# Graph layer and experts: the tiles of h all ahead of the count loop, and new orders of three engines' queues

**Profile.** The page is one execution under the profiler, slowest core; times in us unless marked ns, Lnnn a source line. Parts: engine busy times, 40 slices in busy tenths (PEclk is TensorE's granted clock), DMA queues, the critical chain, the costliest instruction groups (busy, mean ns, idle before and its releaser), DMA issues.

```text
span 767.2 us, 10781 instructions
## 1 busy us (share of the span) xinstructions
PE 699.3 (91%) x3555; PEld 538.0 (70%) x3555; DVE 480.1 (63%) x959; ACT 269.7 (35%) x381; POOL 101.3 (13%) x83
## 2 busy tenths in 40 slices
PE   3876999979999994499999999999999999999993
PEld 1533545568988884387887887887878787888882
DVE  6778878814326787475468468477778685365442
ACT  5465112223421226042144244245555552141121
POOL 3000000000000000212121122122222232111111
PEclk9988999989999997599999999999999999999997
DMA  6000001000006623612291491676675842242111
GB/s 239 1 1 0 0 1 56 0 3 1 1 0 225 243 83 114 266 28 35 69 375 28 129 338 27 202 252 242 211 266 188 306 147 41 51 169 43 28 28 28
DMA packets 22969, 85.64 MB, mean 112 GB/s; under 512 B 4458, under 2 KB 4714, under 8 KB 15760
## 3 DMA queue, kind: packets, MB, share of 16 engines
q1 hardware_dynamic: 17216, 71.62, 24.8%
q0 software_dynamic: 5712, 13.48, 9.2%
HBM read 72.85 MB, written 12.24 MB: 111 GB/s over the span
## 4 chain that ended last, share of the span: by engine, by line
PE 79%; DVE 9%; ACT 5%; issue 4%; DMA 1%; DVEq 0%; POOL 0%; ACTq 0%; SPq 0%; POOLq 0%
PE ps L1337 41%; PE ps L575 8%; PE ps L613 6%; PE ps L648 6%; PE ps L480 6%; PE ps L1317 5%; DVE wlo L1442 5%; PE ps L633 4%; ACT whi L1391 2%; PE ps L462 1%; DMA xg<-expert_inputs,next_i 1%; DVE ysb L1430 1%; DVE a L1457 1%; ACT xnT L707 1%; ACT apart L697 1%
## 5 line engine op out<-in xcount | busy, mean ns | idle before, releaser
L1337 PE MATMUL ps<-whi,xlo 128*128 128x512 f32 x384 | 106.2, 398 | 0.0
L1337 PE MATMUL ps<-whi,xhi 128*128 128x512 f32 x384 | 104.1, 393 | 0.7 <-ACT xhi L1386 0.7
L1442 DVE TENSOR_TENSOR wlo<-raw,whi 128x2048 fp32r<-128x2048 f32 x45 | 101.6, 2285 | 2.8 <-ACT whi L1391 2.8
L1337 PE MATMUL ps<-wlo,xhi 128*128 128x512 f32 x384 | 103.3, 391 | 0.0
L1399 ACT ACTIVATE ahi<-ps 128x512 fp32r<-128x512 f32 x48 | 28.8, 599 | 167.0 <-PE ps L1317 167.0
L1337 PEld LDWEIGHTS ps<-whi,xhi 128*128 128x128 f32 x384 | 72.5, 189 | 16.7 <-ACT xhi L1386 1.1
L1337 PEld LDWEIGHTS ps<-wlo,xhi 128*128 128x128 f32 x384 | 72.4, 189 | 15.6
L1337 PEld LDWEIGHTS ps<-whi,xlo 128*128 128x128 f32 x384 | 70.9, 190 | 13.8
L1277 POOL DMA_INDIRECT xg<-expert_inputs,next_i x26 | 40.9, 1572 | 277.7 <-DVE next_i L1437 258.9
L1391 ACT ACTIVATE whi<-raw 128x2048 fp32r<-128x2048 f32 x42 | 77.2, 1906 | 0.0
L1000 DVE TENSOR_SCALAR hot<-iota,key 128x640 bf16<-128x640 f16 x208 | 66.7, 381 | 16.2 <-PE ps L575 12.1
(11 more groups left out here) (206 smaller groups left out, 901.3 us busy)
## 6 DMA issues: line engine op xcount, KB each, us to landing
raw<-in_wall SPq DMA_DIRECT2D x48, 1024.0 KB, 6.0
bias<-in_fc1b SPq DMA_DIRECT2D x8, 1024.0 KB, 7.9
xres<-in_x SPq DMA_DIRECT2D x3, 768.0 KB, 6.4
expert_inputs<-xn SPq DMA_DIRECT2D x9, 256.0 KB, 2.1
out<-xres SPq DMA_DIRECT2D x9, 256.0 KB
Wg<-in_W SPq DMA_DIRECT2D x2, 1024.0 KB, 7.9
bias<-in_fc2b SPq DMA_DIRECT2D x8, 256.0 KB, 8.9
xg<-expert_inputs,next_i POOLq DMA_INDIRECT x26, 5.3
```

The source lines that it names most:

```text
L1337: mm = pe.matmul(o, l[:, k, :], w(e, c)[:, k, :], start=start and n == 0, stop=stop and n == len(steps) - 1)
L1442: v.tensor_tensor(wlo_flat(place(e, c)), loaded(e, c), whi_flat(place(e, c)), ALU.subtract)\
```

**Starting point.**

| what | value |
| --- | --- |
| time, median of 3 | 766.72 us (765.62 to 767.67) |
| the profiled execution's own time | 768.93 us |
| its span | 767.2 us |
| mean granted clock of TensorE | 0.963 |
| count loop's first matmul to the last copy of counts | 69.3 to 154.1 us of the span |
| TensorE busy | 699.3 us (91%) |
| VectorE busy | 480.1 us (63%) |
| ScalarE busy | 269.7 us (35%) |
| GpSimd busy | 101.3 us (13%) |

**Task.**

```python
# x: [1250, 512], 20000 edges src -> dst (sorted by dst), and a self-loop for each node
def gcn_conv(x, row, col, W, b, n):
    h = x @ W
    deg = segment_sum(ones, col, n)
    dis = where(deg > 0, rsqrt(deg), 0)
    return segment_sum(h[row] * (dis[row] * dis[col])[:, None], col, n) + b

def gnn(x, W1, b1, W2, b2):
    return gcn_conv(relu(gcn_conv(x, W1, b1)), W2, b2)

x = x + gnn(layernorm(x), W1, b1, W2, b2)
x = x + moe(layernorm(x))   # 8 experts, top 2, silu-gated, hidden 1024
```

**Change tried.** All ten tiles of h are made ahead of the count loop, with the last two in banks 6 and 7; the loop keeps only the blocks. The degrees' second part comes before the search for the groups that each block uses, and tile t+1 is in part transposed ahead of tile t's product. The queues of TensorE, ScalarE and VectorE get new orders. ScalarE copies the upper parts of tiles 6 to 9 just ahead of the loop, and VectorE takes the lower parts of those tiles after blocks 1 to 4. GpSimd makes the source places of the last 32 groups, so VectorE makes 56 in four parts and not 88 in five; ScalarE still makes 72. ScalarE's table for the square root is loaded at its start. The diff, with the declaration of one semaphore left out:

```diff
--- before.py
+++ after.py
@@ -43,9 +43,9 @@
 PER = P // DB
 DEG_PART = 80
 ACT_HOT = 72
+POOL_HOT = 32
 ACT_BATCH = 8
-DVE_PARTS = 5
-PE_EARLY = 7
+DVE_PARTS = 4
 KD = D // P
 EX = 8
 TOP = 2
@@ -346,7 +347,7 @@
 
 
     LG_BANKS = (1, 0, 2)
-    H_BANKS = (2, 3, 4, 5, 2, 3, 4, 5, 4, 5)
+    H_BANKS = (2, 3, 4, 5, 2, 3, 4, 5, 6, 7)
     GROUPS = [(0, 512), (512, 1024), (1024, NP)]
     bank = lambda i: ps[:, i, :]
     flat = ps[:, :, :].rearrange("p b n -> p (b n)")
@@ -447,6 +448,11 @@
         step(pool.iota(pad_row[:, :], pattern=[[0, 1]], base=N + 1, channel_multiplier=1,
                        allow_small_or_imprecise_dtypes=True))
 
+        pool.wait_ge(key_made, 1)
+        for q in range(ET - POOL_HOT, ET):
+            f = pool.tensor_scalar(stat_s[:, q, :], iota[:, 0:P], nslo[:, q:q + 1], 0.0, ALU.add, ALU.is_equal)
+        f.then_inc(stat_pool, 1)
+
     @program("tensor")
     def _(pe):
 
@@ -468,21 +474,16 @@
                 pe.wait_ge(xnT_made, t - 1)
             transposes(t, xn[:, t % 2, :], bank(6 + t % 2)).then_inc(xnT_ps, 1)
 
-        def h_quarter(t, k):
-            if k == 0:
-                if t == 0:
-                    pe.wait_ge(w1_in, 16)
-                pe.wait_ge(xnT_made, t + 1)
-                free = [s for s in range(t) if H_BANKS[s] == H_BANKS[t]]
-                if free:
-                    pe.wait_ge(hhi_made, free[-1] + 1)
-                    pe.wait_ge(hlo_made, free[-1] + 1)
-            return pe.matmul(bank(H_BANKS[t]), xnT[:, t % 2, k, :], Wg[:, k, :],
-                             start=(k == 0), stop=(k == KD - 1))
-
         def h_tile(t):
+            if t == 0:
+                pe.wait_ge(w1_in, 16)
+            pe.wait_ge(xnT_made, t + 1)
+            free = [s for s in range(t) if H_BANKS[s] == H_BANKS[t]]
+            if free:
+                pe.wait_ge(hhi_made, free[-1] + 1)
+                pe.wait_ge(hlo_made, free[-1] + 1)
             for k in range(KD):
-                mm = h_quarter(t, k)
+                mm = pe.matmul(bank(H_BANKS[t]), xnT[:, t % 2, k, :], Wg[:, k, :], start=(k == 0), stop=(k == KD - 1))
             mm.then_inc(h_ps, 1)
 
         def degrees(part, a, b):
@@ -499,16 +500,11 @@
         pe.transpose(bank(1)[0:ET - P, P:2 * P], dst_f[:, P:ET], ident[:, :]).then_inc(dstT_ps, 1)
 
         turn_x(0)
+        turn_x(1)
         h_tile(0)
-        turn_x(1)
-        h_tile(1)
         degrees(0, 0, DEG_PART)
         turn_x(2)
-        h_tile(2)
-        pe.wait_ge(used_made, 1)
-        pe.transpose(bank(1)[0:2 * NB, 0:P], used[:, 0, 1:3, :].rearrange("p q b -> p (q b)"), ident[:, :])
-        pe.transpose(bank(1)[0:2 * NB, P:ET], used[0:ET - P, 1, 1:3, :].rearrange("p q b -> p (q b)"),
-                     ident[0:ET - P, 0:ET - P]).then_inc(usedT_ps, 1)
+        h_tile(1)
         degrees(1, DEG_PART, ET).then_inc(deg_ps, 1)
 
 
@@ -519,20 +515,32 @@
             mm = pe.matmul(bank(0)[:, ND:ND + NT], sel[:, P - DB - r * DB:2 * P - DB - r * DB], by_row[:, r, :],
                            start=(r == 0), stop=(r == PER - 1))
         mm.then_inc(spread_ps, 1)
+        h_tile(2)
         turn_x(3)
         h_tile(3)
+        turn_x(4)
+        turn_x(5)
+        h_tile(4)
+        pe.wait_ge(used_made, 1)
+        pe.transpose(bank(1)[0:2 * NB, 0:P], used[:, 0, 1:3, :].rearrange("p q b -> p (q b)"), ident[:, :])
+        pe.transpose(bank(1)[0:2 * NB, P:ET], used[0:ET - P, 1, 1:3, :].rearrange("p q b -> p (q b)"),
+                     ident[0:ET - P, 0:ET - P]).then_inc(usedT_ps, 1)
+        turn_x(6)
+        h_tile(5)
         pe.wait_ge(lim_made, 1)
         pe.matmul(bank(1)[0:1, 0:2 * NB], lim[:, :], ident[0:2 * NB, 0:2 * NB], start=True, stop=True)\
           .then_inc(limT_ps, 1)
+        turn_x(7)
+        h_tile(6)
         pe.wait_ge(dis_made, 1)
         pe.wait_ge(ranges_made, 1)
         pe.matmul(bank(1)[0:1, 0:1], many_b[:, :], ones_b[:, 0:1], start=True, stop=True)\
           .then_inc(many_summed, 1)
-        for t in range(4, PE_EARLY):
-            turn_x(t)
-            h_tile(t)
-        for t in (PE_EARLY, PE_EARLY + 1):
-            turn_x(t)
+        turn_x(8)
+        h_tile(7)
+        turn_x(9)
+        h_tile(8)
+        h_tile(9)
 
 
         n_hot = pe.alloc_register("pe_hot")
@@ -541,8 +549,7 @@
         pe.wait_ge(many_found, 1)
         pe.wait_ge(stat_act, ACT_HOT // ACT_BATCH)
         pe.wait_ge(stat_dve, DVE_PARTS)
-        pe.wait_ge(hhi_made, 2)
-        pe.wait_ge(hlo_made, 2)
+        pe.wait_ge(stat_pool, 1)
         pe.wait_ge(pool_made, 18)
         for j in range(EG):
             pe.sem_inc(hot_free[j], 1)
@@ -554,8 +561,9 @@
 
             left, right = bank(2 * (b % 2)), bank(2 * (b % 2) + 1)
             if b == 1:
-                pe.wait_ge(hhi_made, PE_EARLY - 1)
-                pe.wait_ge(hlo_made, PE_EARLY - 1)
+
+                pe.wait_ge(hhi_made, 6)
+                pe.wait_ge(hlo_made, 6)
             if b >= 2:
                 pe.wait_ge(ct_made, b - 1)
             t, r = b * B // P, b % (P // B)
@@ -579,14 +587,6 @@
             pe.matmul(left[:, 0:1], eye_b[:, :], zero_b[:, :], start=False, stop=True, skip_group_check=True)
             pe.matmul(right[:, 0:1], eye_b[:, :], zero_b[:, :], start=False, stop=True,
                       skip_group_check=True).then_inc(counts_ps, 1)
-            late = PE_EARLY + b // 2
-            if late < NT:
-                for k in range(KD // 2):
-                    mm = h_quarter(late, KD // 2 * (b % 2) + k)
-                if b % 2 == 1:
-                    mm.then_inc(h_ps, 1)
-                elif late + 2 < NT:
-                    turn_x(late + 2)
 
         large = pe.value_load(many_i[0:1, 0:1], min_val=0, max_val=1)
 
@@ -712,11 +712,12 @@
             act.activation(hhi[:, t, :], bank(H_BANKS[t]), ACT.Copy, scale=dis[:, t:t + 1])\
                .then_inc(hhi_made, 1)
 
+        act.preload_act_table(ACT.Sqrt)
         act.wait_ge(pool_made, 1)
         source_places(0)
         root(1, sd[:, 0:3], mv[:, 0:3, 1])
+        source_places(1)
         copy_xT(0)
-        source_places(1)
         copy_xT(1)
         source_places(2)
         copy_xT(2)
@@ -726,24 +727,26 @@
         copy_xT(3)
         act.wait_ge(dis_made, 1)
         upper_h(0)
+        upper_h(1)
         source_places(4)
-        upper_h(1)
         copy_xT(4)
-        root(4, sd[:, 6:9], mv[:, 6:9, 1])
-        source_places(5)
         upper_h(2)
         copy_xT(5)
         upper_h(3)
+        root(4, sd[:, 6:9], mv[:, 6:9, 1])
+        source_places(5)
+        copy_xT(6)
+        upper_h(4)
         root(5, sd[:, 9:10], mv[:, 9:10, 1])
         source_places(6)
-        copy_xT(6)
-        upper_h(4)
-        source_places(7)
         copy_xT(7)
         upper_h(5)
+        source_places(7)
+        copy_xT(8)
         source_places(8)
-        copy_xT(8)
-        upper_h(6)
+        copy_xT(9)
+        for t in range(6, NT):
+            upper_h(t)
 
         act.wait_ge(many_found, 1)
         large = act.value_load(many_i[0:1, 0:1], min_val=0, max_val=1)
@@ -755,12 +758,6 @@
                 act.activation(to[:, :, :, b * B:(b + 1) * B],
                                ps[:, 2 * (b % 2):2 * (b % 2) + 2, 0:HOTW // 2]
                                .rearrange("p q (k n) -> p q k n", n=B), ACT.Copy).then_inc(ct_made, 1)
-                late = PE_EARLY + b // 2
-                if late < NT:
-                    if b % 2 == 1:
-                        upper_h(late)
-                    elif late + 2 < NT:
-                        copy_xT(late + 2)
 
         with act.If(large != 0):
             counts_out(CTx)
@@ -866,7 +863,7 @@
             one_hot(hot_blk, iota[:, 0:ND], dhi_f, a, b).then_inc(deg_hot_made, 1)
 
         def source_places(i):
-            n = ET - ACT_HOT
+            n = ET - ACT_HOT - POOL_HOT
             one_hot(stat_s, iota[:, 0:P], slo_f, ACT_HOT + n * i // DVE_PARTS,
                     ACT_HOT + n * (i + 1) // DVE_PARTS).then_inc(stat_dve, 1)
 
@@ -940,16 +937,14 @@
         v.wait_ge(pool_made, 1)
         degree_places(0, DEG_PART)
         normed(2)
-        groups_used()
         degree_places(DEG_PART, ET)
         stats_of(1, 2)
+        source_places(0)
+        v.wait_ge(deg_ps, 1)
+        v.tensor_copy(degs[:, :], bank(0)[0:DB, 0:ND]).then_inc(degs_made, 1)
         v.wait_ge(root_made, 2)
         norm(1)
         normed(3)
-        limits()
-        v.wait_ge(deg_ps, 1)
-        v.tensor_copy(degs[:, :], bank(0)[0:DB, 0:ND]).then_inc(degs_made, 1)
-        normed(4)
         v.wait_ge(spread_ps, 1)
         v.tensor_scalar(t4[:, 3, :], bank(0)[:, ND:ND + NT], 1.0, None, ALU.add).then_inc(var_made, 1)
         v.wait_ge(var_made, 3)
@@ -958,31 +953,31 @@
         v.wait_ge(root_made, 3)
         rsqrt(dis[:, :], sdd[:, :], t4[:, 3, :], t4[:, 0, :], t4[:, 1, :])
         v.sem_inc(dis_made, 1)
+        normed(4)
+        lower_h(0)
+        groups_used()
+        normed(5)
+        lower_h(1)
```

(40 more changed lines are left out.)

**Outcome.** The kernel now needs 0.69% less time.

| | before | with the change |
| --- | --- | --- |
| time, median of 8 runs each | 767.62 us (765.62 to 770.46) | 761.83 us (760.78 to 765.08) |
| ratio | | 0.9931, 95% interval 0.9908 to 0.9954 |
| span of the profiled execution | 767.2 us | 758.8 us |
| loop's first matmul | 69.3 us | 73.1 us |
| last copy of counts ended | 154.1 us | 147.0 us |

The kernel is 0.7% faster, 5.3 us of 766.7 by the ratio (the two medians are 5.8 us apart). The two profiled executions differ by more, 8.4 us, of which 7.1 us are there when the counts are done. So a stage compared between two executions can be off by some microseconds.

What follows compares the result with a forecast made beforehand. TensorE was taken to bound the span up to the end of the counts. The loop starts 4.6 us later and takes 9.0 us less (83.7 to about 74.7 us): -4.4 us, so 762.3 us, range 756.5 to 768.5.

Steps and rivals of the forecast that it cites:

- TensorE is the limit up to the end of the counts: Before the counts TensorE waits 4.2 us for copies of transposed tiles, and 5.7 us at the door for ScalarE's source places.
- The loop loses 11.4 us: Count loop: six half tiles of h, 1.82 us each, and a transposition of about half a microsecond leave it.
- VectorE's four lower halves: In the loop: lower halves of h that VectorE takes between blocks cost about 1.5 us, estimated as half their work.
- The rest, put at 2.4 us: In the loop: some 64 hot rows at 0.35 us and not 0.32 us each cost about 2.4 us.
- The first block gets 1.5 us back by the clock: Loop's first block: it ran at a granted clock of 0.80; TensorE busy up to the door gives 1.5 us back.
- The loop starts 4.6 us later: At the loop's door: 11.5 - 5.7 - 3 - 1.7 + 3.5 us, a start 4.6 us later.
- Transposing ahead: Ahead of the loop: transposing a tile ahead should hide about 3 of the 4.2 us of copies.
- The slow tile: Ahead of the loop: one tile took 5.37 instead of 3.70 us; about 1.7 us returns when the clock stays up.
- New waits: Ahead of the loop: about 3.5 us, since ScalarE meets square roots and source places ahead of copies in its queue.
- the 11.5 us of work: Ahead of the loop TensorE gets three more tiles, 3 x 3.70 us, and a transposition.
- GpSimd's 32 places have slack: Ahead of the loop: GpSimd's 32 source places have slack; no size given.
- The strongest way to a slower end: ScalarE's and VectorE's fixed queues hold up transposed tiles; door 10 us later, about 768 us or more; slower 0.15.

**Why the prediction came true, and which of its terms did not.**

The cause of the gain: before, TensorE stood idle for 5.7 us at the start of the count loop (its door), waiting for ScalarE's last one-hot source places, and then ran at half clock for 6 us, while three tiles of h (11.1 us of matmuls) were still to be done inside the loop. With the change those tiles fill that idle time and the loop starts at full clock. The loop starts 3.8 us later (73.1 against 69.3 us) and takes 10.9 us less (73.9 against 84.7 us), so the counts are done 7.1 us earlier in the profiled executions; by the runs the kernel is 0.69% faster (ratio 0.9931, 0.9908 to 0.9954), 5.3 us. Moving the tiles with all orders left as they were gave 2.5 us (0.9967); the new orders and GpSimd's places, with the tiles left in the loop, gave nothing and cost 3.0 us (1.0039). Together they gave 5.3 us. So the move is the part that pays by itself. That the orders add to it once TensorE has tiles to work on at the door is likely, but not settled: the intervals of the move alone (0.9943 to 0.9990) and of the whole change overlap.

Point by point:

- The forecast: The time falls by 4.4 us, to 762.3 us. Measured 5.3 us by the ratio, and a median of 761.83 us. The mechanism of the gain was right. That the sum came so near is in part luck: in the profiled executions the counts are done 7.1 us earlier, and inside the terms, below, errors cancel.
- The forecast: TensorE is the limit up to the end of the counts, and ScalarE's source places hold the loop's door. Right for the kernel before: its chain runs through ScalarE's last places to the door, and with the new orders and the tiles in the loop a change in ScalarE's queue alone, source places ahead of a square root, opened the door 2.7 us earlier (66.5 against 69.2 us), where VectorE's places became the last. Not right to the end for the changed kernel: from 57.0 to 69.5 us the chain that ended last runs through ScalarE, whose source places stand between the copies of tiles 7 to 9.
- The forecast: The loop loses 11.4 us and gives 3.9 us back to the slower pace of the hot rows. The loop fell by 10.9 us, of which its first block brought about 2.4 us (14.1 to 11.7 us). So 11.4 + 2.4 - 10.9 = 2.9 us were given back. The part for VectorE's four lower halves, put at 1.5 us, measured 1.6 us: with them after the loop it took 72.3 and not 73.9 us. The rest, put at 2.4 us because VectorE no longer fills its buffers ahead during a half tile, is left with 1.3 us.
- The forecast: The first block gets 1.5 us back by the clock. Undersized: 2.4 us. 32 matmuls took 7.28 us at a granted clock of 0.50, and 16 took 2.30 us at 1.00. The Trainium skill, "TensorE: Matmul & The Clock Gate", Part 1, says that an idle TensorE gets half clock, 1.2 GHz; the trace agrees, with 0.50 after 5.7 us of idle time.
- The forecast: The loop starts 4.6 us later. It started 3.8 us later, but by other terms than the forecast's.
  - Transposing ahead was put at 3 us of the copies' 4.2 us. It hid 3.3 us: TensorE waited 0.9 us for copies up to tile 6.
  - The slow tile, put at 1.7 us, was not won back: two tiles took over 5 us in both kernels (5.13 and 5.37, then 5.33 and 5.13).
  - Not listed at all was a wait of 2.7 us for the lower half of the tile that had the PSUM bank before; it is gone. Nor was TensorE's first wait, for the first normed tile, which fell from 8.4 to 7.1 us. Before, ScalarE loaded its table for the square root (1.28 us) just ahead of the first root; with the change it does so at its start.
  - New waits, put at 3.5 us, came to 5.9 us: 1.3 us more for the degrees, 3.0 us for normed tiles, and 1.6 us for the copies of tiles 7 to 9 that stood behind source places in ScalarE's queue, since ScalarE had waited 6.8 us at a square root.
  - Together with the 11.5 us of work and the 5.7 us of idle time filled, these terms add up to 4.4 us (11.5 - 5.7 - 3.3 - 2.7 - 1.3 + 5.9), near the 3.8 us measured. Two terms missing, one not won and one too small cancelled out.
  - With the square root one step later ScalarE waited 1.6 us, and the door opened about 2.4 us earlier, once the spread that was there before the step is taken off.
- The forecast: GpSimd's 32 places have slack. Right. They took 36.6 us, ended at 45.6 us, and the door opened at 73.1 us. With no places on GpSimd, VectorE finished its own at 70.6 and not 68.2 us, and TensorE waited 0.66 us.
- The strongest way to a slower end, a door 10 us later through fixed queues, did not come, though the mechanism is there; it costs one copy at a time, 1.0, 0.3 and 0.2 us in the trace, and with the gaps that these waits leave between the tiles about 2.4 us at the door.

What stays open: why the new orders with the tiles in the loop are slower than before by the runs (770.1 against 766.7 us), when their profiled execution had the counts done 1.2 us earlier. With the square root one step later as well, the door opened 2.8 us earlier than before and the counts were done 3.2 us earlier, and the runs were still slower (768.8 against 766.6 us). The runs of both have a lower mean granted clock (0.959 against 0.965), and TensorE's idle time at the door is 10.4 and 8.2 us and not 5.7 us. In each of these kernels slower runs go with a lower clock, by 0.50 to 0.76 us for each 0.001, which is enough for the differences; that the idle time at the door causes the lower clock is argued, not shown. How the 2.8 us between the tiles alone (0.9967) and the whole change (0.9931) divide among the orders, GpSimd's places and the early load of the square root's table isn't settled either: those intervals overlap, and the table was never changed by itself.

**What to carry to other kernels.**

Where the busiest engine stands idle at a door that another engine opens, independent work of its own that lies behind the door is worth moving ahead of it: here the idle time of 5.7 us was filled, and the clock was 1.00 and not 0.50 when the door opened. Reordering queues so that the busiest engine is done sooner brought nothing by itself while another engine held the door; look at who opens it first. When a run of one change is set against another, look first where the two executions stood before the change takes effect: here 1.3 us one way and 1.7 us the other were spread. In an in-order queue, put bulk work with slack ahead of an operation that will wait, and not behind it: here 3.5 us of source places fitted in a wait of 6.8 us, and the door opened about 2.4 us earlier.

**What the runs showed of the hardware.**

GpSimd was held up for whole operations of VectorE. Its source places in the changed kernel, by stretches (length; busy and instructions; clock of TensorE, DMA share, GB/s), then VectorE's timeline, then the durations of GpSimd's places (min/median/max in ns):

```profile
12.00:18.20 6.20, 6.20 (x2) 1.00 0.66 210
...
18.70:24.80 6.10, 6.10 (x2) 1.00 0.01 3
...
11.96 2.81 DVE L858 TENSOR_TENSOR hot_dlo<-iota,dlo_f 128x2560 bf16<-128x2560 f16 x1
14.70 3.48 DVE L858 TENSOR_TENSOR hot_blk<-iota,dhi_f 128x3200 bf16<-128x3200 f16 x1
...
L453 POOL TENSOR_SCALAR stat_s<-iota,nslo x31: 707/712/6612, 9.9 to 45.0; 128x128 bf16<-128x128 f16 x31
```

A place takes 0.71 us (the median), but only two lay in the 6.2 us in which VectorE made its first pair of one-hot builds, from 11.96 to 18.18 us, and two in the 6.1 us of the second pair; the longest took 6.6 us. All 32 took 36.6 us, and at 0.71 us each they would take 22.8 us. VectorE lost nothing on those builds. The Trainium skill, "SBUF — State Buffer", section "Who interferes with whom", says that a VectorE instruction with two SBUF inputs contends with a GpSimd instruction that reads SBUF, and that the pair of ports they share is an exclusive lock; the trace agrees, with 6.6 us against 0.71 us for the GpSimd instruction that lay beside both builds of a pair. In the other direction the delays seen were small: a tensor_scalar of VectorE on 128x3 took 0.33 us beside GpSimd and 0.17 us at the same place without GpSimd's places.

A place of 128x128 costs 0.71 us on GpSimd, 2.02 / 14 = 0.14 us on VectorE, and (2.33 + 1.06) / 8 = 0.42 us on ScalarE, which makes eight in two steps.
